# Third layer norm and router products inside cross-attention, ranks by two first-place passes, slot tables inside the first expert

**Profile.** The page is one execution under the profiler, slowest core; times in us unless marked ns, Lnnn a source line. Parts: engine busy times, 40 slices in busy tenths (PEclk is TensorE's granted clock), DMA queues, the critical chain, the costliest instruction groups (busy, mean ns, idle before and its releaser), DMA issues. The chain is left out here.

```text
span 4070.7 us, 85297 instructions
## 1 busy us (share of the span) xinstructions
PE 3752.8 (92%) x28101; PEld 3217.9 (79%) x28101; DVE 2371.8 (58%) x5513; ACT 1741.6 (43%) x4280; POOL 1300.7 (32%) x1200
## 2 busy tenths in 40 slices
PE   6999999999679999999999998638999999999997
PEld 5888888888567887778877775637898898988986
DVE  4888888888546665666656664573434433334342
ACT  3545545555335555555555553103333333333332
POOL 1333333333225555555555554001102012022011
PEclk8999999999889999999999998558999999999998
DMA  3122222222233433334333431504333243233231
GB/s 110 50 61 60 56 56 65 52 61 52 91 97 99 108 101 95 103 103 107 101 96 102 103 90 49 148 6 112 94 98 111 76 117 111 80 109 111 85 99 53
DMA packets 319070, 354.23 MB, mean 87 GB/s; under 512 B 45135, under 2 KB 231991, under 8 KB 318996
## 3 DMA queue, kind: packets, MB, share of 16 engines
q1 hardware_dynamic: 309396, 325.67, 29.6%
q0 software_dynamic: 9600, 27.58, 2.4%
HBM read 189.05 MB, written 38.65 MB: 56 GB/s over the span
## 5 line engine op out<-in xcount | busy, mean ns | idle before, releaser
L1482 DVE TENSOR_REDUCE x_mx<-x_psS 112x1 f32<-112x752 f32 x512 | 481.4, 940 | 454.5 <-PE x_psS L1092 450.4
L2200 DVE TENSOR_TENSOR hid<-e_psU,act_g 128x280 f32<-128x280 f32 x256 | 115.1, 450 | 759.1 <-PE e_psU L34 759.1
L1330 ACT ACTIVATE x_pt<-x_psE 125x448 f32<-125x448 f32 x768 | 389.5, 542 | 324.5 <-PE x_psE L1104 318.7
L1004 POOL TENSOR_TENSOR part<-x_pt 125x448 f32<-125x448 f32 x256 | 292.5, 1142 | 608.7 <-ACT x_pt L1330 608.4
L2028 POOL TENSOR_TENSOR ex_y<-ex_y,ex_cur 112x2560 f32<-112x2560 f32 x8 | 45.5, 5691 | 1041.2 <-ACT ex_y L2176 1041.2
L562 POOL TENSOR_TENSOR qks<-qks,cos 128x448 f32<-128x448 f32 x128 | 147.8, 1154 | 699.1 <-DMA qks<-qk 699.1
L1092 PE MATMUL x_psS<-k_st,q_st 97*112 97x376 f32 x1024 | 284.7, 359 | 37.5 <-DVE x_mx L1482 22.9
L2133 ACT ACTIVATE act_g<-e_psG 128x280 f32<-128x280 f32 x256 | 103.6, 405 | 497.6 <-PE e_psG L34 497.5
L32 PE MATMUL e_psG<-ex_hi,g_hi 128*128 128x280 f32 x1024 | 299.6, 293 | 8.0 <-DVE g_lo L2194 6.7
L32 PE MATMUL pj<-xT_hi,win_hi 128*128 128x224 f32 x1024 | 303.1, 296 | 1.8 <-DVE xT_lo L634 1.7
L34 PE MATMUL e_psG<-ex_hi,g_lo 128*128 128x280 f32 x1024 | 298.9, 292 | 0.0
(11 more groups left out here) (280 smaller groups left out, 10847.8 us busy)
## 6 DMA issues: line engine op xcount, KB each, us to landing
k_st<-kT SPq DMA_DIRECT2D x768, 93.8 KB, 2.1
raw_g<-in_L_ffn_wg SPq DMA_DIRECT2D x128, 256.0 KB, 3.2
raw_u<-in_L_ffn_wu SPq DMA_DIRECT2D x128, 256.0 KB, 3.4
raw_d<-in_L_ffn_wd SPq DMA_DIRECT2D x128, 256.0 KB, 2.7
qks<-qk SPq DMA_DIRECT2D x512, 56.0 KB, 2.0
q_st<-qT SPq DMA_DIRECT2D x384, 56.0 KB, 2.0
ctxt<-in_ctx SPq DMA_DIRECT2D x16, 1125.0 KB
xt<-in_x SPq DMA_DIRECT2D x16, 448.0 KB, 3.6
```

The lines of the kernel that those rows point to most:

```text
L1004: pool.tensor_tensor(part[:], pt[j][:, 0, :], pt[j][:, 1, :], ALU.add).then_inc(parted, 1)
L1330: act.activation(pt[j][:, i, :], psE[(j + i) % 2][0:KR, 0:2 * T], ACT.Exp, scale=XD ** -0.5).then_inc(exp_done, 1)
L1482: dve.tensor_reduce(mx[:, j, h:h + 1], psS[0:HT, :, 0:376], AX.XY, ALU.max).then_inc(s_taken, 1)
L2200: dve.tensor_tensor(h[i][:, halves[s]], psU[:, 0:CH], act_g[i][:, halves[s]], ALU.mult).then_inc(S["mul"], 1)
```

**Timings so far.**

| stretch, us from the start of the span | what runs | PE busy | DVE busy | PE clock |
|---|---|---|---|---|
| 2400 to 2500 | cross-attention, towards its end | 93.37 | 59.93 | 0.94 |
| 2520 to 2540 | the last output projections | 15.15 | 2.86 | 0.70 |
| 2540 to 2560 | router block starts | 0.59 | 4.08 | 0.55 |
| 2560 to 2580 | router block | 13.38 | 18.34 | 0.50 |
| 2620 to 2640 | router block ends | 17.12 | 3.92 | 0.50 |
| 2660 to 2680 | search over the bits | 4.36 | 13.83 | 0.50 |
| 2720 to 2740 | slot tables | 17.12 | 20.00 | 0.50 |
| 2755 to 2760 | first gather of rows | 0.39 | 0.00 | 0.50 |
| 2770 to 2900 | first expert | 130.00 | 48.91 | 1.00 |

**Task.**

```python
x = x + attn(layernorm(x), W_in, b_in, W_out, b_out)            # 16 x 224 x 512
x = x + xattn(layernorm(x), ctx_768, mask, Wq, Wk, Wv, Wo)
x = x + ffn(layernorm(x), router_w, wg, wu, wd)

def ffn(x, router_w, wg, wu, wd):                               # E = 8, K = 2, N = 3584
    capacity = int(1.25 * N / E)                                # 560
    probs = softmax(xf @ router_w.T)                            # [N, 8]
    topw, topi = top_k(probs, 2); topw = topw / (topw.sum(-1) + 1e-6)
    # (expert, weight) pairs sorted by expert, then by falling weight; ties by token
    rank = position within the expert; keep = rank < capacity
    disp[e, rank] = xf[token]                                   # [8, 560, 512]
    eo = (silu(disp @ wg) * (disp @ wu)) @ wd                   # 512 -> 2048 -> 512
    out[token] += eo[e, rank] * weight * keep
```

**Patch.** In cross-attention, the finished rows of batch b - 2 stay in `xres`; DVE takes their statistics and an inverse square root in pieces between the maxima, ACT writes the normalised rows to `xr`, PE turns them (units N0, N1) and multiplies them by the router's weights (unit L), and ACT copies the logits to `logits`, which outlives the block. SyncE stores `xr` to `rows_w`. The inverse square root takes 3 rounds in place of 4, each of 3 operations in place of 4. The last two batches are done behind the last group. The router block is gone. The ranking block and the experts' block are one block: weights of the first expert are fetched at its start; the two chosen experts of a token are found by two passes that each mark the first place; the search loses a copy per step and its sums are taken in the faster f32 form; the slot table of expert 0 alone is made ahead of the experts, and those of experts 1 to 7 inside expert 0. PE turns each gathered tile of the first expert as it lands. All products and sizes of the experts are as before.

```diff
 
 UNITS = ("K10 V04 K11 M1_0 V05 Q2 M0_0 Q3 X0 X1 "
-         "K20 V10 K21 M1_1 V11 V12 V13 M0_1 O0 "
+         "K20 V10 N0 K21 M1_1 V11 N1 V12 V13 L M0_1 O0 "
          "K30 O1 V14 K31 M1_2 V15 C00 C10 Q0 C20 M0_2 C01 Q1 C11 C21 "
          "K00 V00 K01 M1_3 V01 V02 M0_3 V03").split()
 U_PRE = "X0 X1 C00 C10 C20 C01 C11 C21 Q0 Q1 K00 K01 V00 V01 V02 V03".split()
-U_FIRST = [n for n in UNITS if n not in ("M1_0", "O0", "O1")]
+U_FIRST = [n for n in UNITS if n not in ("M1_0", "O0", "O1", "N0", "N1", "L")]
+U_SECOND = [n for n in UNITS if n not in ("N0", "N1", "L")]
 U_LAST = [n for n in UNITS if n[0] not in "XC" and n not in ("Q0", "Q1", "K00", "K01", "V00", "V01", "V02", "V03")]
-U_LAST = U_LAST + ["M1_4", "O0_end", "O1_end"]
+U_LAST = U_LAST + "M1_4 N0_14 N1_14 L_14 O0_end O1_end N0_15 N1_15 L_15".split()
 
 
...
+                    def turn_rows(u, b, h):
+                        pe.wait_ge(xr_ready, 2 * b + h + 1)
+                        o = bank(u)
+                        for k in range(KD):
+                            m = pe.transpose(o[:, k * HT:(k + 1) * HT], xr[:, h, k * P:(k + 1) * P], ident[0:HT, 0:HT])
+                        m.then_inc(pj_full, 1)
+
+                    def route(u, *n_units):
+                        for x in n_units:
+                            done(x)
+                        o = bank(u)
+                        for h in range(2):
+                            for k in range(KD):
+                                m = pe.matmul(o[0:HT, h * E:(h + 1) * E], xrT[h][:, k, :], rwT[:, k, :], start=(k == 0), stop=(k == KD - 1))
                         m.then_inc(pj_full, 1)
 
                     def turn_max(u, t, i):
...
+                    def normalise(b):
+
+                        act.wait_ge(rln, RLN_STEPS * b + RLN_STEPS)
+                        if not below(b, 1):
+                            act.wait_ge(xr_stored, 16 * b)
+                        for h in range(2):
+                            act.activation(xr[:, h, :], xres[:, h, :], ACT.Identity, bias=lnw[:, 6 + h:7 + h],
+                                           scale=lnw[:, 2 + h:3 + h]).then_inc(xr_ready, 1)
+
+                    def out_rows(u, h):
...
+                    exps(n - 1, 1, range(3))
+                    normalise(B - 2)
+                    exps(n - 1, 2, range(3))
+                    for h in range(2):
+                        out_rows(unit_of(B - 1, f"N{h}_14"), h)
+                    exps(n - 1, 3, range(3))
+                    out_logits(unit_of(B - 1, "L_14"), B - 2)
+                    normalise(B - 1)
+                    for h in range(2):
+                        out_rows(unit_of(B - 1, f"N{h}_15"), h)
+                    out_logits(unit_of(B - 1, "L_15"), B - 1)
 
...
+                    def router_norm(b, part, units=None):
+
+                        k = RLN_STEPS * b
+                        a, y, w, shift = (lnw[:, 2 * i:2 * i + 2] for i in range(4))
+                        if part == 0:
+                            for h, u in enumerate(units):
+                                hold(dve, gate, pj_free[u.bank], u.after)
+                                dve.bn_stats(stats[:, h, :], xres[:, h, :]).then_inc(rln, 1)
+                        elif part == 1:
+                            hold(dve, gate, rln, k + 2)
+                            for h in range(2):
+                                dve.bn_aggr(mv[:, h, :], stats[:, h:h + 1, :]).then_inc(rln, 1)
+                            dve.wait_ge(rln, k + 4)
+                            dve.tensor_scalar(w, mv[:, :, 1], EPS, None, ALU.add).then_inc(rln, 1)
+                        elif part == 2:
+                            dve.wait_ge(rln, k + 5)
+                            dve.tensor_scalar(y.bitcast(I32), w.bitcast(I32), 1, None, ALU.arith_shift_right).then_inc(rln, 1)
+                            dve.wait_ge(rln, k + 6)
+                            dve.tensor_scalar(y.bitcast(I32), y.bitcast(I32), -1.0, float(0x5F3759DF), ALU.mult, ALU.add).then_inc(rln, 1)
+                        else:
+                            n = k + 7 + 3 * (part - 3)
+                            dve.wait_ge(rln, n)
+                            dve.tensor_tensor(a, y, y, ALU.mult).then_inc(rln, 1)
+                            dve.wait_ge(rln, n + 1)
+                            dve.scalar_tensor_tensor(a, a, -0.5, w, ALU.mult, ALU.mult).then_inc(rln, 1)
+                            dve.wait_ge(rln, n + 2)
+                            dve.scalar_tensor_tensor(y, a, 1.5, y, ALU.add, ALU.mult).then_inc(rln, 1)
+                            if part == 5:
+                                dve.wait_ge(rln, n + 3)
+                                dve.scalar_tensor_tensor(shift, mv[:, :, 0], -1.0, y, ALU.mult, ALU.mult).then_inc(rln, 1)
 
...
+                    router_norm(B - 1, 0, [unit_of(B - 1, f"O{h}_end") for h in range(2)])
+                    for part in range(1, 6):
+                        router_norm(B - 1, part)
...
-                    full = (HT, NT, E, E)
-                    mine, other = prob[:].unsqueeze(3).to_broadcast(full), prob[:].unsqueeze(2).to_broadcast(full)
-                    dve.tensor_tensor(above[:], other, mine, ALU.is_gt)
-                    done(dve.tensor_tensor(tied[:], other, mine, ALU.is_equal))
-                    tri = const(C_TRI, E * E)[0:HT].rearrange("p (e f) -> p e f", e=E).unsqueeze(1).to_broadcast(full)
-                    done(dve.tensor_tensor(tied[:], tied[:], tri, ALU.mult))
-                    done(dve.tensor_tensor(above[:], above[:], tied[:], ALU.add))
-                    done(dve.tensor_reduce(rank[:], above[:], AX.X, ALU.add))
...
+                for source in (prob, rest):
+
+                    done(dve.tensor_reduce(small[:], source[:], AX.X, ALU.max))
+                    done(dve.tensor_tensor(pick[:], source[:], over(small), ALU.is_equal))
+                    done(dve.tensor_tensor(pick[:], pick[:], order, ALU.mult))
+                    done(dve.tensor_reduce(small[:], pick[:], AX.X, ALU.max))
+                    done(dve.tensor_tensor(pick[:], pick[:], over(small), ALU.is_equal))
+                    done(dve.scalar_tensor_tensor(rest[:], pick[:], -2.0, source[:], ALU.mult, ALU.add))
+                done(dve.scalar_tensor_tensor(prob[:], rest[:], -0.5, prob[:], ALU.is_lt, ALU.mult))
...
-                    for s in range(RADIX_STEPS):
-                        bits = const(C_BITS + 3 * s, 3).bitcast(I32)
-                        done(dve.tensor_tensor(cand[:].bitcast(I32), thr[:].bitcast(I32).to_broadcast((P, 3)), bits, ALU.bitwise_or))
-                        for i in range(3):
-                            m = dve.tensor_scalar(hits[:, i, :], w[:], cand[:, i:i + 1], 0.0, ALU.is_ge, ALU.add,
-                                                  accum_out=count[:, i:i + 1])
-                        m.then_inc(counted, 1)
-                        dve.wait_ge(summed, s + 1)
-                        done(dve.scalar_tensor_tensor(chosen[:, 1:4], psC[:, 0:3], CAP - 0.5, cand[:], ALU.is_ge, ALU.mult))
-                        done(dve.tensor_reduce(thr[:], chosen[:], AX.X, ALU.max))
-                        done(dve.tensor_copy(chosen[:, 0:1], thr[:]))
...
+                for s in range(RADIX_STEPS):
+                    old, new = chosen[s % 2], chosen[(s + 1) % 2]
+                    bits = const(C_BITS + 3 * s, 3).bitcast(I32)
+                    done(dve.tensor_tensor(cand[:].bitcast(I32), old[:, 0:1].bitcast(I32).to_broadcast((P, 3)), bits, ALU.bitwise_or))
+                    for i in range(3):
+                        m = dve.tensor_scalar(hits[:, i, :], w[:], cand[:, i:i + 1], 0.0, ALU.is_ge, ALU.add,
+                                              accum_out=count[:, i:i + 1])
+                    m.then_inc(counted, 1)
+                    if s == 2:
+                        low(0, 1, raw_g, g_hi, g_lo, "gu_hi", "gu_lo")
+                    elif s == 3:
+                        low(0, 2, raw_u, u_hi, u_lo, "gu_hi", "gu_lo")
+                    elif s == 4:
+                        done(dve.tensor_scalar(some[:], w[:], 0.0, None, ALU.is_gt))
+                    dve.wait_ge(summed, s + 1)
+                    done(dve.scalar_tensor_tensor(old[:, 1:4], psC[:, 0:3], CAP - 0.5, cand[:], ALU.is_ge, ALU.mult))
+                    done(dve.tensor_reduce(new[:, 0:1], old[:], AX.X, ALU.max))
+                thr = chosen[RADIX_STEPS % 2][:, 0:1]
+
...
-                    for e in range(E):
-                        for h in range(2):
-                            if e:
-                                dve.wait_ge(one_used, 2 * e + h - 1)
-                            shape = (HT, B, HT)
-                            col = h * P + e * B
-                            dve.tensor_tensor(onelo[h][:], lo[:, col:col + B].unsqueeze(2).to_broadcast(shape),
-                                              const(C_IOTA, HT)[0:HT].unsqueeze(1).to_broadcast(shape),
```

(174 more changed lines are left out.)

919 lines of the change are left out of this document (393 added, 526 removed).

**Forecast.** Cross-attention was taken as PE-bound, with nothing filling PE before the first expert. There 37 + 12 + 5 + 68 + 16 = 138 us replaces 226, saving 88; after about 12 and 3 given back, net 73: 4000 us, range 3970 to 4030.

**After the run.** The edit saved 1.8% of the run time.

The changed kernel takes 3998.16 us (median of 4 runs, 3996.3 to 4002.45), the kernel before 4072.68 us beside it; the ratio is 0.982 with a 95% interval of 0.9804 to 0.9835, so the gain of 1.8% is clear of the noise. The profiled span fell from 4070.7 to 3997.0 us, by 73.7.

A forecast was written before the change was run, and what follows sets the result against it.

The forecast's parts named there:

- nothing fills PE: Between cross-attention and the first expert PE was said to lack work for some 226 us, most of it at half clock.
- 37 us added to cross-attention: Router turns and products moved into cross-attention: 40 us of PE at full clock, counted as 37 given 4% idle.
- the norm's DVE and ACT work per batch should fit into idle time: In cross-attention, the norm's about 5 us of DVE and 3 of ACT per batch, of some 80, were taken as hidden.
- 12 us behind the last batch: After cross-attention, the last batch's residual, statistics, seventeen small operations, turn and product can't be hidden: 12 us.
- 5 for the change of blocks: Between cross-attention and the ranking, closing one block and opening the next, with the stores landing: 5 us.
- 68 us of ranking: Ranking's DVE chain shrinks from 110 to 68 us: operations save 6, radix loop 5 to 7, tables 28 to 31.
- 16 to the first product: Before the first expert matmul, rows per tile and weights fetched early leave 16 us of the 19.
- 15 us given back in the first expert: Fourteen of 16 table groups move inside the first expert: 12 us of PE at full clock, about 3 for DVE.
- The 3 us for DVE holding up the expert: In the first expert, DVE delaying an expert's multiply or splits was to cost about 3 us.
- The chances: For the whole kernel's time: faster 0.95, same 0.02, slower 0.03.
- The way to a slower time: In cross-attention, norm pieces between maxima delay PE 1.5 us at each of 64 groups; with table stalls, 4095 us; slower 0.03.
- the 30 us of stalls in the first expert: In the slower case, the tables stall the first expert by 30 us.

**Why the prediction was right in its sum.**

**The main cause.** 226 us between cross-attention's last output projection and the first expert product, with PE busy for half of them and at half clock, became 86 (from 2594 to 2680.5 us in the trace after). Two parts did it. With cross-attention and the router block as before and only the ranking and the tables new, the kernel took 4026.2 us, so these give 45.6 us; moving the norm, the turns and the products into cross-attention gives 28.0 more, down to 3998.2. The second number is the net of two large ones: logits ready 84.4 us sooner after the last score, and cross-attention's stretch of scores 52.9 us longer.

**What bounds where the change acts: right for cross-attention and the ranking, not for the router block.** In cross-attention PE sets the pace, and it grew. In the ranking a chain of operations on DVE does, 110 us before, and the gap shrank as the chain did. But that "nothing fills PE" between cross-attention and the first expert doesn't hold: in the router block PE was busy without a break from 2580 to 2637 us, at half clock, and set the pace itself. The sum goes by lengths, so this didn't touch it.

```profile
2580.00:2637.00 57.00, 57.00 (x312) 56.30 (x312) 27.72 (x93) 14.26 (x28) 0.00 (x0) 0.50 0.54 162
```

**37 us added to cross-attention: too small, and wrong in its parts.** The forecast halved the router's 79.9 us of PE at half clock, took off 3 for idle time, and let the norm's work on DVE and ACT be free. The stretch of scores grew by 52.9 us: PE was busy for 42.7 us more in it, and idle for 10.2 us more. Taking parts away one after the other, in the changed kernel, it shrank

- by 25.9 us with a quarter of the products. By the windows' clock 10.6 of these are short falls of the granted clock, which had not been forecast and which vanish with the products;
- by 4.3 us more with a quarter of the turns;
- by 13.7 us more without the statistics and the inverse square root on DVE;
- and 9.0 us stayed: with a quarter of its router work left PE was busy for 5.7 us more than before the change, and idle for 3.3 us more. Whether ACT's scaling or the stores to `rows_w` cause this idle time was not tried.

If the quarter that stayed costs like the three that went (this is reckoned, not run), PE's own time for turns and products is (15.3 + 4.3) / 0.75 = 26 us. The forecast's 37 counted sixteen batches, of which fourteen stand between the scores, so 32 there. Part of the difference is that turns fill waits which PE has anyway: without three quarters of them PE was idle for 2.9 us more. The products fill none: without three quarters of them PE's idle time went from 75.8 to 73.8 us. The step that failed is "the norm's DVE and ACT work per batch should fit into idle time": without the pieces on DVE the kernel took 12.1 us less, and with the products and turns cut to a quarter 15.0 us less. DVE was busy for only 63 of 100 us before, but its pieces stand between the maxima, PE refills the one score tensor only when a maximum is taken, and PE's idle time ahead of the scores had gone from 23.3 to 31.9 us.

**12 us behind the last batch and 5 for the change of blocks: too large.** It was 12 us in all. The thirteen small operations on 112 x 2 elements behind the statistics took 2.6 us, 0.2 us each.

**68 us of ranking and 16 to the first product: too large by 10.** Measured, they are 61.1 and 13.3. Of the shortening, 106.6 to 61.1 us, the two passes for the chosen experts gave 6 (five operations of 2.3 us became twelve of 0.46), the search 6 (a step from 2.64 to 2.24 us), and the tables and all that goes with them nearly all the rest: with all tables ahead again the ranking up to the first product was 30.8 us longer.

**15 us given back in the first expert: right in size.** 12.3 us, all of it PE's own time for table products (13.2 us busy). The 3 us for DVE holding up the expert didn't come: PE waited for no one-hot tile.

**Why 4000 was met.** Up to its last output projection cross-attention grew by 54.5 us, 17.5 more than forecast. This was made up by 10 in the ranking and the first gather, 5 behind cross-attention and 3 in the first expert. That the sum came within 2 us of the measured time is the work of misses that cancel; the terms missed by 3 to 17 us. The chances fit the sum less well: 4000 us is 1.8% below the kernel before, and where less than 2% is called the same time, forecast and result are both "same", to which a chance of 0.02 was given.

**The way to a slower time** had named the right mechanism, pieces between the maxima that delay PE, and had it at 1.5 us per group of heads. Measured, 12.7 us over 64 groups is 0.2 us per group. Its 4095 us is 4000 and 64 times 1.5; the 30 us of stalls in the first expert, named beside it, are not in it. The stalls didn't come.

**What to carry to other kernels.**

Work that is moved out of a stretch where the bounding engine idles, and into one where it is busy, costs there: its own time less the waits that it fills, plus what its small companions delay. Here 84 us gained cost 53, and nearly half of that cost was not the moved matmuls' own time but came with DVE's pieces and the clock's falls (13.7 and 10.6 us). Count the companions by where they stand in their engine's order, not by its busy share. Of a chain that must stay, move out what only later stages need: seven of eight tables were wanted only when their expert began, and inside the first expert they cost 12 us, where having them ahead of it costs 31.

**What the runs showed of the hardware.**

The granted TensorE clock fell from 2.4 to 1.2 GHz for some 3.4 us at a time in the middle of cross-attention, in six places between 1280 and 2440 us, while PE was busy for 95% of that stretch and waited 0.55 us at most between the products and the fall. Each of the six came some 2 us behind the end of sixteen narrow passes of the router's products (8 columns each, 1.65 us together). In the same kernel with a quarter of these products PE waits as long there (0.50 us in the batch compared), and no 20-us window was below full clock; without the norm's pieces on DVE there were seven falls. Not each batch has one. Between the blocks of the changed kernel the clock is at its lower level from about 2600 us until some 4 us into the expert products, as with PE busy for 3.19 of 20 us from 2620 us on:

```profile
2620.00:2640.00 20.00, 3.19 (x9) 2.51 (x9) 16.12 (x84) 0.00 (x0) 0.00 (x0) 0.50 0.10 27
```

The Trainium skill, page "TensorE: Matmul & The Clock Gate", section "What's actually happening", has the gate at one of two levels, set by how busy PE has been of late. The row from 2620 us agrees. The same page's section "HAM oscillation — how this bites in real kernels" puts the rule as keeping PE free of long idle gaps; by the trace of the changed kernel that was not enough here, since the clock fell behind a stretch in which PE was hardly idle. Which property of those passes brings the fall was not tried.
